# Edge placement in a moving window of 300 columns, one matmul for two counts, and an attribute product with an operand in PSUM

## The edit

Columns are numbered differently: the part of the rank above 512 selects a hundred columns, and the source block lies within it. The first loop is cut into three segments of turns (0 to 5, 5 to 8, 8 to 13), and in each only 300 of the 500 columns are written, by a one-hot that is 300 wide. The one-hot of the source block is written a second time, into the tile that holds types and attributes, and one matmul of 57 columns takes the place of two (24 and 25); one addition takes the place of two. The four later passes take their chunks in another order and store them to the same places as before. In the attribute product, the one-hot of the source block lies in one buffer of PSUM instead of two in SBUF. A check that all edges found a slot replaces that on the block's size.

```diff
+QCOLS = 4 * TB
+NEAR = 3 * QCOLS
+SEGMENTS = ((0, 5), (5, 8), (8, PASSES))
-DST_ROWS, SRC_ROWS, SB_ROWS = slice(32, 32 + TC), slice(64, 64 + A), slice(64, 64 + TB)
+DST_ROWS, SRC_ROWS, SB_ROWS = slice(96, 96 + TC), slice(32, 32 + A), slice(64, 64 + TB)
+TYPE_ROWS, COUNT_ROWS = slice(96, 96 + T), slice(64, 96 + TC)
+MC, MT = 32 + TC, 32
...
+        def near_passes():
+            for at, (p0, p1) in enumerate(SEGMENTS):
+                ends_here = at < len(SEGMENTS) - 1
+                yield p0, p1 - ends_here, [at] * SUB
+                if ends_here:
+                    yield p1 - 1, p1, [at] * (SUB - 1) + [at + 1]
...
                     cols = RECORD_COLS if k == 1 else 4 * P
-                    eng.dma_start(x1_d[i * P:(i + 1) * P, 0:cols], xs[:, i % XS, 0:cols])\
+                    at = (i % TB * QS + i // TB) * P
+                    eng.dma_start(x1_d[at:at + P, 0:cols], xs[:, i % XS, 0:cols])\
...
-                        last = mm(ps[:, 7, 0:NTILE], lane1h[:, slot, t, :], big[:, slot, t * NTILE:(t + 1) * NTILE],
+                        last = mm(ps[:, 7, at * QCOLS:at * QCOLS + NEAR], lane1h[:, slot, t, :],
+                                  big[:, slot, t * NEAR:(t + 1) * NEAR],
                                   start=False, stop=False, skip_group_check=True)
...
-                            mm(ps[DST_ROWS, 2 + s % 2, 0:P], mark[:, s, t * TC:(t + 1) * TC], onehot[:, s % 2, t, :],
-                               start=t == 0, stop=t == G - 1)
-                        for t in range(G):
-                            last = mm(ps[SB_ROWS, 2 + s % 2, 0:P], own[:, :, t + 1], onehot[:, s % 2, t, :],
-                                      start=t == 0, stop=t == G - 1)
+                                last = mm(ps[COUNT_ROWS, 2 + s % 2, 0:P], mark[:, s, t, :], onehot[:, s % 2, t, :],
+                                          start=t == 0, stop=t == G - 1)
...
-                    sb_ = i // QS
-                    if i % QS == 0 and sb_ % CB == 0:
+                    sb_ = i % TB
+                    if i < TB and sb_ % CB == 0:
                         after(eng, "rows_kept", k, sb_ // CB + 1)
...
-                            last = act(away[:, t * NTILE:(t + 1) * NTILE], iota[:, 0:NTILE], ACT.Abs, scale=-1.0,
-                                       bias=slot_col[:, s, t:t + 1])
+                                last = act(away[:, t * NEAR:(t + 1) * NEAR], iota[:, ats[s] * QCOLS:ats[s] * QCOLS + NEAR], ACT.Abs, scale=-1.0,
+                                           bias=slot_col[:, s, t:t + 1])
...
-                        act(big[:, s % 2, 0:G * NTILE], away, ACT.Relu, scale=-1.0, bias=wt("ones")[:, 0:1])\
+                            act(big[:, s % 2, :], away, ACT.Relu, scale=-1.0, bias=wt("ones")[:, 0:1])\
...
-                vec.memset(flat[:, ZERO:ZERO + 4096], 0.0).then_inc(q("zeros"), 1)
+                all_stored(eng, 0)
+                vec.memset(big[:, 1, :], 0.0).then_inc(q("zeros"), 1)
...
+                        vec.tensor_tensor(mark[:, s, :, 0:TB], over_lanes(iota[:, 0:TB], G), over_tiles(src_sb[:, tiles], TB),
+                                          ALU.is_equal)
...
-                        st.did(vec.tensor_tensor(nodes[DST_ROWS, ds(base, P)], nodes[DST_ROWS, ds(base, P)],
-                                                 ps[DST_ROWS, 2 + s % 2, 0:P], ALU.add))
-                        vec.tensor_tensor(nodes[SB_ROWS, ds(base, P)], nodes[SB_ROWS, ds(base, P)],
-                                          ps[SB_ROWS, 2 + s % 2, 0:P], ALU.add).then_inc(q("counted"), 1)
+                        vec.tensor_tensor(nodes[COUNT_ROWS, ds(base, P)], nodes[COUNT_ROWS, ds(base, P)],
+                                          ps[COUNT_ROWS, 2 + s % 2, 0:P], ALU.add).then_inc(q("counted"), 1)
...
                 if a >= 2:
                     eng.wait_ge(q("attr_mm"), a - 1)
-                hi = by_group(ahi[:, a % 2, :], TB)
+                if a >= 1:
+                    eng.wait_ge(q("attr_prod"), a)
+                hi = by_group(ps[:, 6, P:P + G * TB], TB)
```

More of the change, by code:

```diff
@@ L196, in one @@
                 return loop_buffers.enter_context(nc.sbuf_tensor(name, shape, dt))
-            big = one("big", [P, 2, 4096])
+            big = one("big", [P, 2, G * NEAR])
             row_idx = one("row_idx", [P, NT + AHEAD * G], I32)
@@ L210, in graph_kernel @@
             msg = one("msg", [P, SUB, G, P])
-            mark = one("mark", [P, SUB, G * TC])
+            mark = one("mark", [P, SUB, G, MC])
             idx_buf = one("idx_buf", [P, SUB, G], I32)
@@ L285, in graph_kernel @@
         flat = big[:].rearrange("p a b -> p (a b)")
-        ROWS = 6144
-        ZERO = 4096
+        lanes_flat = lane1h[:].rearrange("p a b c -> p (a b c)")
+        rows_i, falls = lanes_flat[0:NG, 0:GE].bitcast(I32), lanes_flat[0:NG, GE:2 * GE - 1]
         tmp_flat = tmp[:].rearrange("p a b -> p (a b)")
@@ L359, in graph_kernel, with gcn_tile @@
         GCN = 5
+        def near_passes():
[4 more added lines that the diff above has]
+                    yield p1 - 1, p1, [at] * (SUB - 1) + [at + 1]
+        def gcn_tile(n):
+            r = n % (4 * QS)
+            return r // 4 * QCOLS + n // (4 * QS) * 4 + r % 4
         def feed(k):
@@ L384, in _ @@
             eng.dma_start(w[:, P:W_FIRST * P], w_d[:, P:W_FIRST * P]).then_inc(q("loaded_w"), 16)
-            eng.dma_start(flat[0:NG, ROWS:ROWS + GE].bitcast(I32), dst_rows_d).then_inc(q("loaded"), 16)
+            eng.dma_start(rows_i, dst_rows_d).then_inc(q("loaded"), 16)
             for buf, d in ((dst, dst_d), (src, src_d), (typ, typ_d), (iota[:], iota_d)):
@@ L431, in layer @@
                     eng.wait_ge(q("inv_ready"), 1)
-                    eng.dma_start(inv_d, acc[32:32 + T, 0:NU]).then_inc(q("inv_stored"), 16)
+                    eng.dma_start(inv_d, acc[TYPE_ROWS, 0:NU]).then_inc(q("inv_stored"), 16)
                 else:
@@ L455, in _ @@
                     eng.wait_ge(q("count_mm"), it * SUB + s + 1)
-                    eng.dma_start(mark[:, s, :], mark_d[:, ds((it * SUB + s) * (G * TC), G * TC)])\
+                    eng.dma_start(mark[:, s, :, MT:], mark_d[:, ds((it * SUB + s) * (G * TC), G * TC)]
+                                  .rearrange("p (t c) -> p t c", c=TC))\
                        .then_inc(q(f"mark_loaded_{s}"), 16)
@@ L461, in _ @@
                     eng.wait_ge(q("far_free"), g + 1)
-                    eng.dma_start(mark[:, 0, :], mark_d[:, ds(g * (G * TC), G * TC)]).then_inc(q("far_marks"), 16)
+                    eng.dma_start(mark[:, 0, :, MT:], mark_d[:, ds(g * (G * TC), G * TC)]
+                                  .rearrange("p (t c) -> p t c", c=TC)).then_inc(q("far_marks"), 16)
             eng.wait_ge(q("lanes_ready"), 1)
@@ L556, in _ @@
                 for t in range(GT):
-                    c = g * GT + t
+                    c = gcn_tile(g * GT + t)
                     rows_of(gmsg[:, g % MSLOTS, t, :], gcn_table_d, gcn_idx[:, c:c + 1], q(f"gathered_{g % MSLOTS}"))
@@ L582, in place @@
                     last.then_inc(q("placed"), 1)
+                eng.wait_ge(q("zeros"), 1)
                 eng.sem_inc(q("count_mm"), SUB)
                 eng.sem_inc(q("placed"), 1)
[L586 to L598, removed]
-                        for t in range(G):
[L600 to L604, removed]
-                            mm(ps[DST_ROWS, 2 + s % 2, 0:P], mark[:, s, t * TC:(t + 1) * TC], onehot[:, s % 2, t, :],
-                               start=t == 0, stop=t == G - 1)
-                        for t in range(G):
-                            last = mm(ps[SB_ROWS, 2 + s % 2, 0:P], own[:, :, t + 1], onehot[:, s % 2, t, :],
-                                      start=t == 0, stop=t == G - 1)
[L610 to L613, removed]
@@ new lines, in first_loop @@
+                mm(ps[:, 7, 0:NTILE], wt("ones"), lanes_flat[:, GE:GE + NTILE], start=True, stop=False, skip_group_check=True)
+                for at, (p0, p1) in enumerate(SEGMENTS):
+                    with eng.Fori(p0, p1) as it:
+                        for s in range(SUB):
+                            g = it * SUB + s
+                            own = sb1h[:, s % 2, :].rearrange("p (b t) -> p b t", t=G + 1)
+                            ahead = sb_seen[:, s % 2, :].rearrange("p (b t) -> p b t", t=G + 1)
+                            eng.wait_ge(q("sb_known"), g + 1)
+                            mm(ps[:, 4 + s % 2, 0:TB * G], wt("before"), own[:, :, 1:G + 1], start=True, stop=False)
+                            mm(ps[:, 4 + s % 2, 0:TB * G], wt("ones"), ahead[:, :, 0:G], start=False, stop=True)\
+                                .then_inc(q("rank_mm"), 1)
+                            eng.wait_ge(q("onehot"), g + 1)
+                            eng.wait_ge(q(f"gathered_{s}"), (it + 1) * (16 * G))
+                            for t in range(G):
+                                last = mm(ps[:, s % 2, 0:P], msg[:, s, t, :], onehot[:, s % 2, t, :], start=t == 0,
```

(66 more changed lines are left out.)

13 lines of the change are left out of this document (5 added, 8 removed).

## The computation

```python
# gated layer, first pass: messages of an edge's type and source, summed by target
trans = jnp.einsum('nh,tdh->tnd', h, edge_W[l])
msgs = trans[edge_type, src]
agg = jax.ops.segment_sum(msgs, dst, num_segments=num_nodes)
...
# normalised convolution
msgs = norm[:, None] * x[col]
agg = jax.ops.segment_sum(msgs, row, num_segments=n)
...
# attribute layer: means by target and by source
rec_attr = _scatter_mean(edge_attr, row, N)
sent_attr = _scatter_mean(edge_attr, col, N)
out = jnp.concatenate([x, rec_attr, sent_attr], axis=1)
```

## The kernel as it stood

| | |
|---|---|
| median of 3 runs | 3510.49 us (3489.17 to 3522.49) |
| profiled execution, its own time | 3528.22 us |
| span in the trace | 3526.4 us |
| granted TensorE clock, mean | 0.912 |
| busy: PE, VectorE, ScalarE, GpSimd | 83%, 57%, 30%, 44% |
| 200 to 400 us: PE, VectorE, ScalarE, GpSimd busy | 186.67, 106.29, 123.40, 107.99 us, clock 0.99 |
| 2800 to 3000 us: PE, VectorE, ScalarE, GpSimd busy | 148.36, 108.95, 57.32, 147.97 us, clock 0.82 |
| chain that ended last, by engine | PE 47%, POOL 12%, DMA 12%, DVE 9%, issue 8% |

### Profiler output for the unedited kernel

One profiled execution on the slowest core, in us unless ns is written; L12 is line 12 of the kernel. 1 busy time (PEld: TensorE's weight loads), 2 busy tenths in 40 slices (PEclk: granted clock), 3 DMA queues, 4 the chain that ended last, 5 costly groups with the idle time before them and its releaser, 6 DMA issues.

```text
span 3526.4 us, 49106 instructions
## 1 busy us (share of the span) xinstructions
PE 2921.7 (83%) x16338; PEld 2337.3 (66%) x16338; DVE 2002.4 (57%) x6739; ACT 1065.5 (30%) x1751; POOL 1548.7 (44%) x1641
## 2 busy tenths in 40 slices
PE   6889999998766998888987799888997786777738
PEld 2556655664666995778987799777996554444426
DVE  5445555554446875746764777435773655364514
ACT  2465665664332112340014300241001233232201
POOL 1455555550113660006630166103662677777760
PEclk8999999999878999999999999999996888887868
DMA  6111111110575661677767777677771122222111
GB/s 238 42 42 44 47 44 42 45 45 15 169 232 170 179 177 38 210 255 214 237 184 251 235 236 237 185 257 230 235 211 39 51 53 52 51 54 54 48 46 26
DMA packets 229114, 460.27 MB, mean 131 GB/s; under 512 B 40681, under 2 KB 95337, under 8 KB 228396
## 3 DMA queue, kind: packets, MB, share of 16 engines
q0 software_dynamic: 76992, 217.59, 21.8%
q1 hardware_dynamic: 151924, 240.14, 21.2%
HBM read 309.93 MB, written 147.65 MB: 130 GB/s over the span
## 4 chain that ended last, share of the span: by engine, by line
PE 47%; POOL 12%; DMA 12%; DVE 9%; issue 8%; another core or an unknown queue 7%; ACT 3%; DVEq 1%; SPq 0%; ACTq 0%; POOLq 0%
PE ps L731 20%; POOL gmsg L495 12%; DMA chunks<-xs 11%; PE ps L580 6%; PE ps L717 5%; PE ps L706 3%; ACT xs L1000 2%; PE ps L600 1%; PE ps L605 1%; PE ps L608 1%; DVE deg_part L1483 1%; DVE shot L1479 1%; DVE lane1h L1276 1%; PE ps L765 1%
## 5 line engine op out<-in xcount | busy, mean ns | idle before, releaser
L495 POOL DMA_INDIRECT rec<-chunks,idx x596 | 580.3, 974 | 946.5 <-DMA chunks<-xs 645.5
L731 PE MATMUL ps<-dhot,rec 128*128 128x168 f32 x4768 | 714.9, 311 | 55.7 <-DMA rec<-chunks,idx 24.2
L731 PEld LDWEIGHTS ps<-dhot,rec 128*128 128x128 f32 x4768 | 697.9, 193 | 71.5 <-issue 51.6
L1494 DVE TENSOR_SCALAR dhot<-iota,dcode 128x168 f32<-128x168 f32 x2384 | 569.0, 306 | 192.1 <-PE ps L731 119.1
L706 PE MATMUL ps<-hrow,shot 126*128 126x128 f32 x4000 | 521.4, 292 | 175.2 <-ACT xs L1000 130.7
L495 POOL DMA_INDIRECT gmsg<-gcn_rows,gcn_idx x500 | 537.6, 1075 | 273.1 <-issue 147.2
L706 PEld LDWEIGHTS ps<-hrow,shot 126*128 126x128 f32 x4000 | 495.6, 205 | 200.7 <-ACT xs L1000 152.5
L495 POOL DMA_INDIRECT msg<-messages,idx_buf x416 | 397.9, 956 | 406.0 <-ACT idx_buf L964 286.6
L1000 ACT ACTIVATE xs<-ps 128x512 f32<-128x512 f32 x500 | 290.8, 597 | 424.2 <-DMA chunks<-xs 310.1
L1479 DVE TENSOR_SCALAR shot<-srow,lane_no 126x512 f32<-126x512 uint8 x500 | 238.1, 486 | 313.1 <-PE ps L706 249.7
L580 PE MATMUL ps<-big,lane1h 128*128 128x500 f32 x848 | 383.4, 594 | 24.1 <-issue 22.5
(11 more groups left out here) (239 smaller groups left out, 2850.7 us busy)
## 6 DMA issues: line engine op xcount, KB each, us to landing
chunks<-xs SPq DMA_DIRECT2D x375, 256.0 KB, 4.5
tmp<-inverse_counts SPq DMA_DIRECT2D x36, 1008.0 KB
chunks<-xs SPq DMA_DIRECT2D x125, 258.0 KB, 4.2
srow<-lanes_of_slots SPq DMA_DIRECT2D x100, 320.0 KB, 4.3
messages<-big SPq DMA_DIRECT2D x25, 504.0 KB
rec<-chunks,idx POOLq DMA_INDIRECT x596
gmsg<-gcn_rows,gcn_idx POOLq DMA_INDIRECT x500
msg<-messages,idx_buf POOLq DMA_INDIRECT x416
```

Of the source, the lines that this page charges most:

```text
L495: eng.indirect_dma_start(buf, None, table, bass.IndirectOffsetOnAxis(ap=index, axis=0)).then_inc(sem, 16)
L731: last = mm(ps[:, 4 + i % 2, (v % 3) * WT:(v % 3 + 1) * WT], rec[:, v % RS, j * P:(j + 1) * P], dhot[:, v % DS, j * WT:(j + 1) * WT], star ...
L1494: last = vec.tensor_scalar(dhot[:, v % DS, j * WT:(j + 1) * WT], iota[:, 0:WT], dcode[:, v, j:j + 1], None, ALU.is_equal)
```

## Expected

TensorE was taken to bound the first loop, then GpSimd, whose gathers also bound the normalised convolution: 3510 - 175 (first loop) + 10 (loop changes, later zeroing) - 45 (attribute product) = 3300 us, range 3230 to 3385 us.

## On the chip

New time over old: 14.787, so slower.

The changed kernel takes 52,013.26 us (51,968.97 to 52,052.76), the kernel before 3,520.75 us in the same comparison: a ratio of 14.787, 95% interval 14.749 to 14.825.

The account below looks back on a forecast made before the run.

Parts of the forecast that it names:

- 300 of 500 columns hold every edge of a group: First loop: with 300 of 500 columns the placement falls from 7.3 to 4.4 us a group; no edge loss priced.
- strongest way to no gain: Later passes: 500 chunk stores jump through DRAM; if each lands 0.5 us later, 250 us are lost, about 3550 us.
- TensorE sets the pace, GpSimd then takes over, 10.5 us a group: First loop: a group falls from 13.9 us to 10.5 us, GpSimd pacing; 52 x 3.4 = 175 us saved.
- a group's matmuls, 9.1 us by the forecast: First loop: TensorE's turn falls by 4.8 us to about 9.1 us with narrower placement and joined counts.
- its wait for an index, 4 us a group that the forecast let vanish: First loop: GpSimd idled 4 us for an index ScalarE stages late; afterwards gathers and gaps run about 10 us in a row.
- 45 us from the attribute product: Normalised convolution: one operand in PSUM leaves GpSimd its SBUF access; up to 95 us come back, half taken, 45 us.
- the stage as 720 us for 500 gathers: Normalised convolution: GpSimd's gathers pace it, 500 in about 720 us, against 625 us from median gather and gap.

## Afterwards

### Why the prediction was wrong

The forecast was 3300 us and the kernel took 52,013 us.

**The main cause: 76 edges fell outside their window, and the fallback ran.** The forecast took it as given that 300 of 500 columns hold every edge of a group: it put the price of an edge without a column at nothing and gave no reason. That step failed. From turn 8 on, the window holds ranks from 1,024 within a source block; the last block has only 101 nodes and reaches rank 1,024 two groups later. Its 76 late edges get no column, the count of placed edges stays under 53,125, and the flag sends the five later passes, one after the other, through the general path: 6,500 steps of 7.5 us in which VectorE and TensorE take turns. With the third segment beginning at turn 9, one number changed, the kernel took 3,597.78 us. The kernel before with its flag raised by hand took 51,974.04 us: the fallback accounts for the time but for 0.2% of what was added. The diff held the clue: the flag's check of a block's size gave way to one that counts placed edges, because a block of the right size can now lose edges too. The forecast's strongest way to no gain, chunk stores that jump through DRAM, was the wrong one; it priced instructions and didn't ask which branch the data take.

**"TensorE sets the pace, GpSimd then takes over, 10.5 us a group": wrong even without the fallback.** With the boundary moved, the change still lost 0.7% to the kernel before (ratio 1.007, 1.0041 to 1.0099). The prices of the matmuls were right for the full clock: a group's matmuls, 9.1 us by the forecast, run in 8.6 us where nothing interrupts them. But the loop grew from 13.9 to 15.6 us a group. TensorE's busy time fell by only 2.3 us, from 12.9 to 10.6 us, because its granted clock fell from 0.99 to about 0.80, a mix of its two levels of 1.2 and 2.4 GHz. And its idle time rose from 1.0 to 5.0 us a group, where the forecast had room for 1.4 us (10.5 - 9.1): that is the step that failed here. Of 161 us of idle time in 500 us, 152 us have no releaser in the trace. GpSimd didn't take over either: its wait for an index, 4 us a group that the forecast let vanish, grew to 5.9 us (187.6 us in 32 groups).

Eight matmuls a group that nothing reads took the idle time down to 2.1 us, brought the clock back to 0.91 and let the loop end at 839 us instead of 908 us, about where it ended before the change (841 us); the ratio to the kernel before fell from 1.007 to 0.987. So the loop's loss came with the matmuls that were taken out. That the lower clock alone made the loop longer isn't shown: in the stretch looked at closely, the gaps between matmuls began at the full clock, and the clock fell after them (matmuls of 0.27 us more than a microsecond apart from 310 us, of 0.37 us from 314 us). The Trainium skill, in "TensorE: Matmul & The Clock Gate", Part 1, says that the clock is held at half unless the engine is active, and the traces agree: it fell where the placement shrank and TensorE waited, and rose when matmuls were added. Putting the two counts apart again (ratio 1.0128, 1.0035 to 1.0221, though the clock rose to 0.84) or staging indices a group earlier (1.0052, 1.0033 to 1.007) brought nothing back, so neither the joined count nor the distance at which indices are staged is the cause. What makes TensorE wait stays open.

**"45 us from the attribute product": right mechanism, too large.** With one operand in PSUM the mean gather beside the product fell from 1,064 to 949 ns and the longest from 3,576 to 1,337 ns. The Trainium skill, in "SBUF — State Buffer", section "Who interferes with whom", says that a VectorE instruction with two SBUF inputs contends with a GpSimd instruction that reads SBUF, and one with at most one does not, outside some modes; these durations agree. But the stage got only 10 us shorter, and the kernel too (3,608.52 and 3,597.78 us): GpSimd's 58 us of shorter gathers became other waits for the most part. The forecast also read the stage as 720 us for 500 gathers; the row it read counts 478 of them from 2700 us on, and all 500 take 752 us.

**The scattered chunk stores cost little.** The forecast feared 0.5 us more for each of 500; with the boundary moved the median from issue to landing is 4.5 us for the 375 stores of 256 KB, as before, and 4.4 us for the 125 of 258 KB, before 4.2 us: some 25 us in all at most (an estimate from these medians).

### What to carry to other kernels

Where a change narrows a range by a constant, work out from the inputs whether all data fit, the smallest and the last partition too, and price the fallback first: here one boundary was worth 48 ms against a hoped-for 0.2 ms. A busy engine isn't a bound: before cutting its work, look at who waits for it, and at its idle time and its clock after the cut. A change that shortens one engine's instructions, as PSUM did for the gathers, pays only up to the next one in line: 58 us of shorter gathers were worth 10 us.

### What the runs showed of the hardware that was not expected

Work added to TensorE shortened a loop: the mean of recorded matmul time in 200 us rose from 135 to 173 us, and a group's turn fell from 15.5 to 14.1 us ((908.5 - 104.7)/52 and (839.3 - 104.6)/52, on two chips).

TensorE's matmuls can come more than 1 us apart with nothing in the trace that holds them, and at the full clock: with the boundary moved, three in a row started at 310.78, 312.21 and 314.33 us, the first two of 0.27 us at the full clock, the third of 0.37 us at the lower one.

TensorE's semaphores can arrive late while GpSimd gathers by indirect DMA: VectorE got a rank matmul's semaphore 16 us after the matmul's record, and the waits put down to an unseen releaser made up 133.2 + 86.2 us of 500. The kernel before has such waits too, 165.0 + 7.3 us of 500, none longer than 6.5 us. In the spreading of rows into chunks, where no gather runs within 2 us, all 500 semaphores come within 15 ns of the matmul's modelled end. What delays them stays open: no run took the gathers away, and the trace doesn't show the releaser.
